# A deep-interleaved transformer and state-space kernel: new program orders on all engines

## The edit

Every engine's order in the loop of steady rounds is new, and so are the orders that fill the loop and leave it. The work in a round is the same; a call moved over the edge of the loop has another index, as `norm_x(i - 3)` at the loop's start for `norm_x(i - 2)` at its end. One operation differs: the lower bound on the sums of squares, which was a maximum with a constant (`tensor_scalar`) over 64 columns, is now a `reduce_max` over 64 pairs whose second member is that constant, so `ssq` has two columns for each sum and is filled once at the start. The fence shows the loops of the five engines; of the rest, the orders ahead of and behind the loops are left out.

```diff
@@ -137,6 +137,7 @@
         self.V = m.sb("V", [P, 4, INNER])
         self.ebias = m.sb("ebias", [P, 1])
         self.eps = m.sb("eps", [P, 1])
+        self.ssq = m.sb("ssq", [P, 64, 2])
         self.edge = m.sb("edge", [P, DBLK, KC - 1])
...
             pool.memset(k.eps[:], 1e-5).then_inc(made, 1)
+            pool.memset(k.ssq[:, :, 1], 1e-24).then_inc(made, 1)
             for g in range(2):
...
@@ -635,35 +636,39 @@
 
             arrange_x(0)
             take_state()
-            for n in range(4):
-                spread(0, n)
+            spread(0, 0)
+            spread(0, 1)
+
             for i in STEADY:
-                replicate(i - 6, 6)
-                next_qk(i, 1)
+                spread(i - 1, 2)
+                next_v(i - 1, 1)
+                spread(i - 1, 3)
                 next_qk(i, 2)
-                spread(i, 0)
-                replicate(i - 3, 1)
-                next_v(i, 0)
-                next_qk(i, 3)
-                spread(i, 1)
+                replicate(i - 6, 5)
+                replicate(i - 5, 4)
                 replicate_bc(i - 3, 0)
                 replicate_bc(i - 3, 1)
+                replicate_bc(i - 4, 4)
+                replicate(i - 4, 2)
+                replicate(i - 7, 7)
+                replicate(i - 4, 3)
+                next_qk(i - 1, 3)
+                replicate_bc(i - 3, 2)
+                arrange_x(i + 1)
+                next_qk(i, 1)
+                other_weights(i - 2)
+                spread(i, 0)
+                spread(i, 1)
+                replicate(i - 2, 0)
+                replicate_bc(i - 3, 3)
+                next_v(i, 0)
+                replicate(i - 6, 6)
+                replicate(i - 2, 1)
                 next_qk(i + 1, 0)
-                replicate(i - 3, 2)
-                replicate_bc(i - 3, 2)
-                replicate_bc(i - 3, 3)
-                replicate(i - 2, 0)
-                replicate(i - 6, 7)
-                spread(i, 2)
-                replicate_bc(i - 3, 4)
-                spread(i, 3)
-                arrange_x(i + 1)
-                replicate(i - 5, 5)
-                replicate(i - 4, 4)
-                replicate(i - 3, 3)
-                next_v(i, 1)
-                other_weights(i)
-
+
+            spread(LAST - 1, 2)
+            spread(LAST - 1, 3)
+            replicate(LAST_B, 4)
...
             for i in STEADY:
-                value(i, 2)
-                turn(i, 0)
-                values_out(i - 1, 3)
-                turn(i, 1)
-                value(i, 3)
-                scores(i, 0)
-                turn(i, 2)
+                z_x(i + 2)
+                z_out(i - 9)
                 qk(i + 1, 0)
+                w_out(i - 2, 0)
+                z_sum(i - 5, 0)
+                z_dbc(i - 1)
+                turn(i, 3)
                 qk(i + 1, 1)
-                turn(i, 3)
-                z_x(i + 2)
-                z_sum(i - 5, 0)
-                z_out(i - 9)
-                z_dbc(i - 1)
-                w_out(i - 2, 0)
                 scores(i, 1)
+                qk(i + 1, 2)
                 turn_p(i, 0)
-                qk(i + 1, 2)
+                w_gelu(i - 3, 0)
+                z_dup(i - 1)
                 w_out(i - 2, 1)
-                w_gelu(i - 3, 0)
                 values_out(i, 0)
-                z_dup(i - 1)
                 turn(i, 4)
                 qk(i + 1, 3)
                 w_gelu(i - 3, 1)
                 turn(i, 5)
                 qk(i + 1, 4)
+                w_gelu(i - 3, 2)
                 z_g(i - 4)
                 w_out(i - 2, 2)
-                w_gelu(i - 3, 2)
                 scores(i, 2)
+                qk(i + 1, 5)
                 turn_p(i, 1)
-                qk(i + 1, 5)
+                w_gate(i - 3, 0)
+                w_out(i - 2, 3)
                 qk(i + 1, 6)
-                w_gate(i - 3, 0)
                 turn(i, 6)
+                w_gate(i - 3, 1)
                 values_out(i, 1)
                 turn(i, 7)
-                w_gate(i - 3, 1)
-                w_out(i - 2, 3)
                 qk(i + 1, 7)
                 w_gate(i - 3, 2)
                 scores(i, 3)
-                turn_p(i, 2)
                 mean_x(i - 2)
                 value(i + 1, 0)
+                turn_p(i, 2)
                 z_sum(i - 6, 1)
+                z_sum(i - 8, 3)
                 w_down(i - 3)
-                z_sum(i - 7, 2)
-                z_sum(i - 8, 3)
                 var_x(i - 2)
                 values_out(i, 2)
+                z_sum(i - 7, 2)
                 turn_p(i, 3)
                 value(i + 1, 1)
-
-            turn(LAST, 0)
-            value(LAST, 2)
-            values_out(LAST - 1, 3)
-            turn(LAST, 1)
-            value(LAST, 3)
+                value(i + 1, 2)
+                turn(i + 1, 0)
+                values_out(i, 3)
+                turn(i + 1, 1)
+                value(i + 1, 3)
+                scores(i + 1, 0)
+                turn(i + 1, 2)
+
             z_sum(LAST_B, 0)
-            scores(LAST, 0)
-            turn(LAST, 2)
             turn(LAST, 3)
             scores(LAST, 1)
             turn_p(LAST, 0)
...
@@ -1350,62 +1355,62 @@
                 copy_qk(i, 0)
                 copy_o(i - 1, 3)
                 copy_qk(i, 1)
+                copy_v(i, 2)
                 z_decay(i - 6, 8)
-                copy_v(i, 2)
+                copy_v(i, 3)
+                scale_x(i - 3)
                 z_decay(i - 8, 14)
-                copy_v(i, 3)
                 z_decay(i - 5, 5)
                 copy_qk(i, 2)
                 expo(i, 0)
                 square(i + 1, 0)
-                copy_qk(i, 3)
                 z_tap(i + 2)
                 z_decay(i - 6, 9)
-                scale_x(i - 3)
-                square(i + 1, 1)
                 z_copy_dbc(i - 1)
                 z_decay(i - 8, 15)
+                copy_qk(i, 3)
+                square(i + 1, 1)
+                square(i + 1, 2)
                 copy_p(i, 0)
-                square(i + 1, 2)
                 expo(i, 1)
                 gelu(i - 3, 0)
                 copy_qk(i, 4)
+                copy_o(i, 0)
                 square(i + 1, 3)
                 gelu(i - 3, 1)
                 copy_qk(i, 5)
-                copy_o(i, 0)
                 square(i + 1, 4)
                 gelu(i - 3, 2)
                 z_copy_g(i - 4)
                 z_decay(i - 4, 3)
+                square(i + 1, 5)
                 copy_p(i, 1)
-                square(i + 1, 5)
+                z_copy_dx(i - 1)
+                z_decay(i - 6, 10)
                 expo(i, 2)
                 copy_qk(i, 6)
                 square(i + 1, 6)
-                z_copy_dx(i - 1)
+                z_decay(i - 7, 11)
                 copy_o(i, 1)
                 copy_qk(i, 7)
                 z_silu(i + 1)
+                z_softplus(i - 1)
                 square(i + 1, 7)
-                z_decay(i - 6, 10)
-                z_decay(i - 7, 11)
                 z_decay(i - 4, 4)
-                z_softplus(i - 1)
-                copy_p(i, 2)
+                z_decay(i - 3, 0)
                 expo(i, 3)
-                z_decay(i - 3, 0)
-                z_decay(i - 5, 6)
                 square_x(i - 2)
                 copy_v(i + 1, 0)
+                copy_p(i, 2)
                 guess_q(i + 1)
+                z_decay(i - 5, 6)
                 z_decay(i - 3, 1)
                 z_decay(i - 7, 12)
                 guess_v(i - 2)
                 copy_p(i, 3)
                 copy_o(i, 2)
+                z_decay(i - 7, 13)
                 copy_v(i + 1, 1)
-                z_decay(i - 7, 13)
                 z_decay(i - 3, 2)
                 z_decay(i - 5, 7)
...
@@ -1490,7 +1495,7 @@
                 if not is_step(s):
                     return
                 dve.wait_ge(sq_done, 8 * s + u + 1)
-                dve.reduce_sum(ssq[:, 8 * u:8 * u + 8], sq[:, u % 2, :].rearrange("p (h d) -> p h d", d=DH), AX_X)\
+                dve.reduce_sum(ssq[:, 8 * u:8 * u + 8, 0], sq[:, u % 2, :].rearrange("p (h d) -> p h d", d=DH), AX_X)\
                    .then_inc(ss_done, 1)
 
             def guard_q(s, h=0):
@@ -1498,7 +1503,7 @@
                     return
                 q = part(s, h)
                 dve.wait_ge(ss_done, 4 * h + 4 if s == 0 else 8 * s + 8)
-                dve.tensor_scalar(ssc[:, q], ssq[:, q], 1e-24, None, ALU.max).then_inc(ssc_done, 1)
+                dve.reduce_max(ssc[:, q], ssq[:, q, :], AX_X).then_inc(ssc_done, 1)
 
             def norm_q(s, h=0):
                 if not is_step(s):
...
             for i in STEADY:
                 z_gate(i - 9)
+                z_scan(i - 4, 0)
+                rotate(i, 7)
+                norm_q(i)
+                z_scan(i - 7, 10)
+                z_scan(i - 4, 1)
+                z_scan(i - 8, 12)
+                z_scan(i - 6, 6)
                 res_ff(i - 4)
+                norm_x(i - 3)
+                z_scan(i - 4, 2)
+                z_scan(i - 6, 7)
```

(266 more changed lines are left out.)

11 lines of the change are left out of this document (5 added, 6 removed).

## What the kernel has to compute

```python
xn = layernorm(x)
s  = mamba_block(xn)                    # state-space block, D = 256 channels, N = 16 states
for i in range(6):                      # six layers
    xn = local_attention(shift(xn), Wqkv[i], q_scale[i], k_scale[i], Wo[i]) + xn
    xn = gated_ffn(shift(xn), ln_g[i], ln_b[i], W1[i], b1[i], W2[i], b2[i]) + xn
return x + s * silu(xn)
# local_attention: 16 heads of 64, window 32; q and k are divided by
#   max(norm over the 64 columns, 1e-12), scaled and rotated; softmax over 64 keys
# mamba_block: conv of 4 taps, silu, h[t] = exp(delta A) h[t-1] + delta B x, y = sum_n C h
```

## Baseline

| what | value |
|---|---|
| time, median of 3 runs | 1759.36 us (1758.06 to 1764.4) |
| profiled execution: its own time, its span | 1760.83 us, 1758.8 us |
| PE busy | 1690.8 us (96%) |
| DVE busy | 1526.9 us (87%) |
| POOL busy | 1405.4 us (80%) |
| ACT busy | 1250.7 us (71%) |
| mean granted TensorE clock | 0.989 |
| mean DMA traffic | 65 GB/s |

### Profiler output for the unedited kernel

The page is one execution under the profiler, slowest core; times in us unless marked ns, Lnnn a source line. Parts: engine busy times, 40 slices in busy tenths (PEclk is TensorE's granted clock), DMA queues, the critical chain, the costliest instruction groups (busy, mean ns, idle before and its releaser), DMA issues.

```text
span 1758.8 us, 73907 instructions
## 1 busy us (share of the span) xinstructions
PE 1690.8 (96%) x30944; PEld 985.9 (56%) x30944; DVE 1526.9 (87%) x2751; ACT 1250.7 (71%) x2328; POOL 1405.4 (80%) x1264
## 2 busy tenths in 40 slices
PE   5899999999999999999999999999999999999987
PEld 2455555555555555555555555555555565555552
DVE  7688898989988999889988898898898989988966
ACT  4567687677776777866877668677777677786664
POOL 3576888878888887988889778897888888888872
PEclk9899999999999999999999999999999999999998
DMA  5113232132313322132321413314131242212240
GB/s 138 40 46 77 57 80 64 48 88 51 73 30 87 82 65 49 39 79 64 93 69 30 90 46 71 85 35 95 46 84 30 64 106 65 48 37 59 67 95 24
DMA packets 96694, 114.18 MB, mean 65 GB/s; under 512 B 42398, under 2 KB 62636, under 8 KB 96364
## 3 DMA queue, kind: packets, MB, share of 16 engines
q1 hardware_dynamic: 96364, 109.46, 26.2%
HBM read 19.22 MB, written 1.05 MB: 12 GB/s over the span
## 4 chain that ended last, share of the span: by engine, by line
PE 67%; DVE 14%; issue 7%; POOL 6%; ACT 3%; SPq 1%; DMA 1%; POOLq 0%; DVEq 0%; ACTq 0%
PE bank L709 13%; PE bank L734 9%; PE bank L793 9%; PE bank L725 7%; PE bank L810 6%; PE bank L754 5%; PE bank L771 4%; PE bank L838 3%; DVE qn L1486 3%; DVE qc L1486 3%; PE bank L853 2%; DVE ssq L1493 2%; PE bank L746 2%; PE bank L917 2%; POOL hb L1858 2%
## 5 line engine op out<-in xcount | busy, mean ns | idle before, releaser
L1813 POOL TENSOR_TENSOR AB<-qc,qn 128x512 f32<-128x512 f32 x384 | 487.1, 1274 | 123.6 <-DVE qn L1486 121.8
L1824 POOL TENSOR_TENSOR AB<-AB,rinv 128x512 f32<-128x512 f32 x384 | 391.3, 1042 | 31.0 <-DVE rinv L1511 30.9
L709 PE MATMUL bank<-wqkv,XT 128*128 128x512 f32 x768 | 381.9, 599 | 7.5 <-DVE qn L1486 5.6
L1831 POOL TENSOR_TENSOR Pb<-Pb,p_rden 128x512 f32<-128x512 f32 x192 | 200.4, 1044 | 150.1 <-DVE p_rden L1532 147.9
L1123 ACT ACTIVATE qkT<-bank 128x512 f32<-128x512 f32 x384 | 228.8, 596 | 108.8 <-PE bank L734 107.4
L1114 ACT ACTIVATE sq<-bank 128x512 f32<-128x512 f32 x384 | 228.3, 595 | 96.7 <-PE bank L709 94.7
L1486 DVE TENSOR_TENSOR qc<-bank,rt 128x512 f32<-128x512 f32 x384 | 258.6, 673 | 11.1 <-ACT sq L1114 9.4
L1493 DVE TENSOR_REDUCE ssq<-sq 128x8 f32<-128x512 f32 x384 | 258.5, 673 | 6.0 <-ACT sq L1114 5.3
L1486 DVE TENSOR_TENSOR qn<-bank,rt 128x512 f32<-128x512 f32 x384 | 261.6, 681 | 0.0
L734 PE MATMUL bank<-ident,AB 128*128 128x128 f32 x1536 | 244.7, 282 | 7.8 <-ACT qkT L1123 2.9
L793 PEld LDWEIGHTS bank<-PT,V 64*64 64x64 f32 x12288 | 198.5, 135 | 94.3 <-issue 89.5
(11 more groups left out here) (144 smaller groups left out, 2496.6 us busy)
## 6 DMA issues: line engine op xcount, KB each, us to landing
V<-V SPq DMA_DIRECT2D x672, 64.0 KB
rep<-du SPq DMA_DIRECT2D x64, 512.0 KB, 4.7
wqkv<-in_Wqkv SPq DMA_DIRECT2D x36, 256.0 KB, 3.4
XV<-XT SPq DMA_DIRECT2D x96, 64.0 KB, 2.1
wo<-in_Wo SPq DMA_DIRECT2D x6, 512.0 KB, 5.3
BC<-BC SPq DMA_DIRECT2D x8, 256.0 KB
w<-in_W SPq DMA_DIRECT2D x6, 341.0 KB, 4.6
xin<-in_x SPq DMA_DIRECT2D x4, 256.0 KB, 3.6
```

Source lines behind the costliest of these rows:

```text
L709: pe.matmul(R[u % 2][:], XT[:, s % NB, (u % 2) * P:(u % 2 + 1) * P], wqkv[:, (u // 2) * 512:(u // 2 + 1) * 512], start=True, stop=True).th ...
L1813: pool.tensor_tensor(AB[:, n % NAB, :], qc[:, u % 2, :], qn[:, u % 2, :], ALU.add).then_inc(rs_done, 1)
L1824: pool.tensor_tensor(o, o, r, ALU.mult).then_inc(nm_done, 1)
```

## On the chip

New time over old: 0.9979, so close to no change.

| | before | after |
|---|---|---|
| median, 20 runs each | 1760.4 us (1756.48 to 1764.4) | 1756.68 us (1753.45 to 1762.16) |
| ratio, with 95% interval | 1 | 0.9979 (0.9971 to 0.9987) |
| profiled execution: its time, its span | 1760.83, 1758.8 us | 1753.45, 1751.5 us |
| mean granted TensorE clock in it | 0.989 | 0.994 |

The change saves 3.7 us, 0.21%.

The account below looks back on a forecast made before the run. TensorE was taken to bound the kernel. Gains of 6 to 8 us and 1 to 3 us, less about 4 us for new waits, left about 5 us saved: 1754 us, 8 times in 10 between 1742 and 1767.

Parts of the forecast that it names:

- TensorE bounds the kernel, and only standstill can be won back: Steady stretch: TensorE busy 214.54 of 216 us, matmuls unchanged, so only idle time is winnable, some 11 us over 46 rounds.
- The variance matmul gets cover from a transpose, 6 to 8 us back: At var_x, 6.5 us idle waiting for squares: turn_p now stands before it and square_x comes earlier, regaining 6 to 8 us.
- Scores get a projection as cover, 1 to 3 us: Odd rounds: scores(i, 1) now has a 0.86 us projection ahead, covering weight loads that waited for the copy; 1 to 3 us.
- The 1.37 us issue gap is not a matter of order: On TensorE's path: the 1.37 us "issue" gap does not depend on instruction order, so no gain was counted for it.
- The filling may win or lose 3 us, and the tail is nearly as it was: Both ends, TensorE idle 24.5 us of first 60 and 14.8 of last 59: filling may shift 3 us, tail nearly unchanged.
- About 4 us for new waits of the rearranged lists: All rearranged lists: each brings new waits, together costing about 4 us, subtracted from the gains.
- The reduce_max costs tens of nanoseconds on an engine with spare time: Lower bound on sums of squares: reduce_max reads twice as many elements, some tens of nanoseconds a round, with time to spare.

## Looking back

### Why the prediction of 1754 us was near, and for which wrong reasons

The forecast was 1754 us, 5.4 us less than the kernel before; 1756.68 us was measured, 3.7 us less. The total was close by luck, because steps that missed cancelled each other: gains of 8.3 and 3.1 us at the two ends, where next to nothing was counted on, stood against 8.8 us for a wait that was not named, and the 6 to 8 us that were counted on in the steady rounds did not come.

**The main cause.** New filling and draining orders save time, and one late weight load takes most of it back. With the new filling alone the kernel took 1752.06 us, 8.3 us less than before. With the new end alone it took 1757.21 us, 3.1 us less. With the new middle rounds alone it took 1769.8 us, 9.5 us more. The sum of the three is 1.9 us less, where the whole change measured 3.7 us less; each of the three has a cut between the two orders that the whole change has not, so the sum need not come out. Moving one load (the fourth query/key piece of the next layer) ahead of the copies and replications in the transfer queue's list brought the changed kernel from 1756.68 to 1747.92 us. So the late load costs 8.8 us, and without it the change saves 12.4 us, of which the new filling and the new end make 11.4 us.

**"TensorE bounds the kernel, and only standstill can be won back": right.** In a plain stretch of 216 us TensorE is busy for 214.5 us before and 214.8 us after, and what was won ahead of the loop was still there at the end: 7.8 us of lead at the end of step 6 and 6.3 us at the end of step 46 in the kernel with the new filling alone.

**"The variance matmul gets cover from a transpose, 6 to 8 us back": wrong.** The idle time ahead of it stayed, 6.5 us before and 6.7 us after in seven cases. The prediction read the lists of TensorE and ScalarE and not that of VectorE. What the matmul waits for is VectorE's softmax of the fourth group, then the centring, then on ScalarE the exponential and the square; in both orders they follow each other without a break. These are ScalarE's rows of the timeline, the kernel before first, then the kernel after:

```profile
1051.28 0.63 ACT L1130 ACTIVATE Pb<-Pb 128x512 f32<-128x512 f32 x1 [0.74 <-DVE Pb L1521]
1051.88 0.63 ACT L1173 ACTIVATE sqx<-xc 128x512 f32<-128x512 f32 x1
```

```profile
1046.13 0.63 ACT L1135 ACTIVATE Pb<-Pb 128x512 f32<-128x512 f32 x1 [1.55 <-DVE Pb L1526]
1046.72 0.63 ACT L1178 ACTIVATE sqx<-xc 128x512 f32<-128x512 f32 x1
```

ScalarE stood idle ahead of the exponential in both (0.74 and 1.55 us), so to move the square ahead of other pieces of ScalarE's list could win nothing: the chain hangs on the softmax of VectorE, and TensorE's extra transpose only filled a part of a gap that had grown. From the start of the mean's matmul to that of the variance's it is 2.8 us before and 3.4 us after.

**"Scores get a projection as cover, 1 to 3 us": not seen.** The scores' weight loads waited longer for the copy of queries and keys, 91.5 us in 120 cases against 43.7 us in 64, and TensorE itself lost 1 us at most on it in either kernel. Such a weight-load wait under a busy TensorE is slack that has moved, neither gain nor loss.

**"The 1.37 us issue gap is not a matter of order": wrong.** Three gaps of that kind, 3.8 us in all, stood inside the scores of the kernel before, and the new order has only 0.3 us of them. Three more kernels whose middle rounds were in the old order had 3.8 to 4.2 us, and three more with new ones had 0 to 1.4 us. What makes these gaps stays open. Two small waits of TensorE that the prediction gave no term went too: 2.0 us for VectorE's `qn` ahead of value projections, and 1.1 us for GpSimd's `AB` ahead of transposes. That is what the new steady rounds took off TensorE's waits, and not the ones that the prediction counted on. The lead grew by 3.9 us between the ends of steps 6 and 46, with steps 15 and 39 left out.

**"The filling may win or lose 3 us, and the tail is nearly as it was": wrong, the largest miss.** They gave 8.3 and 3.1 us. TensorE stood idle for 24.5 us of the first 60 in the kernel before, and that row was read as nearly a fixed cost. Part of the filling's gain is clock. The kernel before was granted 0.79 to 0.94 of the full clock between 30 and 80 us, with gaps of up to 2.4 us between its matmuls, and one projection pair in the gaps' wake took 2.08 us where 1.02 us is usual; with the new filling alone every 10 us window of that stretch shows 1.00, and the whole change has 1.00 but for 0.83 from 60 to 70 us. The Trainium skill, "TensorE: Matmul & The Clock Gate", in "What's actually happening", says that idleness of TensorE drops its clock to half, 1.2 GHz, and activity releases it to 2.4 GHz; the two durations of the pair, in the ratio 2.04, agree. No run separates the clock's share of the 8.3 us from that of the other engines' earlier work. An estimate from the mean granted clocks, 0.995 in the median of eleven executions with the new filling against 0.992 of twenty-two before, gives the clock about 0.003 of 1755 us, or 5 us, if TensorE was busy all the while. Nor is it known which of the moves does it: with the first convolution alone moved behind other work of VectorE the kernel took 1764.79 us, 4 us more than before.

At the end the clock is in part chance. From 1690 to 1700 us it is 0.71 before and 1.00 with the new end alone. But the old end's last step took 30.40 us in two kernels where the clock fell there, and 28.15 and 28.14 us in two where it stayed at 1.00, behind the same waits of TensorE; the new end's took 24.66 us in four kernels, with the clock at 1.00. So the new order saves 3.5 us in the last step at the same clock, and 2.3 us of the 5.7 us between the two profiled executions went with the clock.

**"About 4 us for new waits of the rearranged lists": right in kind, under half in size, and not named.** The new wait is the weight load, 8.8 us. The diff showed it: `next_qk(i, 3)` was the seventh entry of the transfer queue's round, and became `next_qk(i - 1, 3)`, a round later, where seven small copies, one broadcast and two replications of 512 KB can stand ahead of it. It landed 7.1 us after its issue at 574.28 us, where 3.6 us is the median, and TensorE had stood still for 4.34 us when it went on. By an estimate from these numbers the late place alone, with the median landing, would have cost 0.8 us of that; the slow landing behind the replications made the rest. It strikes in two of the five changes of layer only, at the ends of steps 15 and 39, as only there two replications of the state-space branch, whose pattern repeats every six steps, are due right ahead of it. Behind the first gap TensorE ran at the lower clock as well (0.50 granted from 582 to 585 us): the pair took 1.69 us and the next transposes 1.06 us, where 1.02 and 0.60 us are usual, and step 15 lost 6.2 us for a gap of 4.34 us. Behind the second gap, of 3.64 us, the clock stayed at 1.00, and step 39 lost 3.8 us. The Trainium skill, "DMA: Bandwidth & Descriptors", in "Anatomy of one DMA — SWDGE (gpsimd) path", adds that a semaphore wait happens on the issuing sequencer and not in the DMA engines, so a transfer behind a waiting entry has not begun. The queue's timeline agrees: its next entry waited 4.8 us for GpSimd's `hb` until 548.97 us, nothing was issued in that time, and the fourth piece was among what stood behind.

**"The reduce_max costs tens of nanoseconds on an engine with spare time": harmless, as said.** With the `tensor_scalar` put back the kernel took 1757.37 us, 0.7 us more and within the noise. The direction was off: the `reduce_max` took 234 ns in the mean of 49, the `tensor_scalar` before it 292 ns.

### What to carry to other kernels

When the engine that sets the pace is 99% busy in the steady part, look for the rest at the ends and at rare events: print the end of every step for both kernels and subtract, and the steps that differ name themselves. In an in-order transfer queue, a load that is needed at one fixed moment must not stand behind transfers that belong to another rhythm; check the rounds where the two rhythms meet, not the average round. Before a clock that differs between two profiles is put down to a change, look at it in a third kernel with the old code in that place. And before a wait counts as winnable, follow its chain through the other engines: cover added on one list does nothing where the work that is awaited starts no earlier.

### What the runs showed of the hardware

- A weight load issued right behind two replications of 512 KB kept the queue for 2.47 us to issue, where the median of the 36 loads took 0.58 us; it landed 7.1 us after its issue against a median of 3.6 us, with the DMA engines 99% busy from 574 to 577 us.
- A `tensor_scalar` maximum over 128x64 on VectorE took 196 ns in the median but up to 766 ns, while a `reduce_max` over twice the elements never took more than 286 ns. What stretches the first was not tried.
- One order of instructions can meet two clocks: the old end's last step took 30.40 us in two kernels in which the granted clock fell there (0.71 and 0.66 in ten us) and 28.15 and 28.14 us in two in which it stayed at 1.00, with the same three short waits of TensorE ahead in all four (0.69, 0.79 and 0.72 us).
